# Zeroing first, small loads on ScalarE's queue, six token buffers, picking and convolutions beside the scatters, and one last stage

**Trace summary.** One profiled execution on the slowest core, in us unless ns is written; L12 is line 12 of the kernel. 1 busy time (PEld: TensorE's weight loads), 2 busy tenths in 40 slices (PEclk: granted clock), 3 DMA queues, 4 the chain that ended last, 5 costly groups with the idle time before them and its releaser, 6 DMA issues. The chain is left out here.

```text
span 377.9 us, 5630 instructions; the slowest of 8 cores (366.0 to 377.9 us)
## 1 busy us (share of the span) xinstructions
PE 210.5 (56%) x1613; PEld 171.9 (45%) x1613; DVE 248.0 (66%) x663; ACT 164.2 (43%) x401; POOL 186.3 (49%) x301
## 2 busy tenths in 40 slices
PE   0662050410136970297999999749858835971330
PEld 0461010400014860186888878648746724761220
DVE  5896059650099660089998786438999996693225
ACT  1700029740185440043646555326776853554242
POOL 8310458886788878200000000008887778777520
PEclk9966555555556796589999999887898978695655
DMA  5999599981111111425667767631111111111112
GB/s 143 347 345 257 180 298 314 317 289 40 43 35 35 43 42 36 118 76 166 186 193 207 192 184 195 184 92 43 42 43 42 43 43 42 39 39 49 29 27 85
DMA packets 49137, 48.40 MB, mean 128 GB/s; under 512 B 5268, under 2 KB 40980, under 8 KB 48080
## 3 DMA queue, kind: packets, MB, share of 16 engines
q1 hardware_dynamic: 43824, 39.25, 35.9%
q0 software_dynamic: 4096, 8.40, 7.5%
q10 hardware_dynamic: 1184, 0.35, 0.4%
HBM read 26.03 MB, written 21.95 MB: 127 GB/s over the span
## 5 line engine op out<-in xcount | busy, mean ns | idle before, releaser
L106 POOL DMA_INDIRECT gate_stage<-token_slots,slot x64 | 61.1, 955 | 119.4 <-SPq L788 100.3
L98 POOL DMA_INDIRECT token_slots<-x_parts,slot x64 | 67.1, 1049 | 42.1 <-DMA token_slots<-zero 16.9
L1341 DVE SCALAR_TENSOR_TENSOR gate_stage<-place,bound,gate_stage 128x128 f32<-128x128 f32 x124 | 35.2, 348 | 13.2 <-ACT gate_stage L1310 13.1
L1310 ACT ACTIVATE gate_stage<-ex_up_ps,gate_back 128x512 f32<-128x512 f32 x31 | 21.3, 687 | 50.6 <-PE ex_up_ps L1280 50.6
L88 POOL MEMSET pause<- 128x256 bf16 x128 | 41.6, 325 | 0.1
L1334 DVE COPY gate_stage<-ex_xt_ps 128x1024 f16<-128x1024 f16 x32 | 21.9, 685 | 23.4 <-PE ex_xt_ps L1256 23.4
L1287 PE MATMUL ex_y_ps<-down_stage,gate_stage 128*128 x232 | 33.6, 288 | 0.1
L1256 PE MATMUL ex_xt_ps<-ident,gate_stage 128*128 128x128 f16 x256 | 21.1, 231 | 19.9 <-DMA gate_stage<-token_slots 19.9
L116 ACT ACTIVATE gate_stage<-gate_stage,pick_w 128x128 f32<-128x128 f32 x64 | 19.5, 390 | 27.9 <-DMA gate_stage<-token_slots,slot 27.9
L1287 PEld LDWEIGHTS ex_y_ps<-down_stage,gate_stage 128*128 128x128 f32 x232 | 28.6, 194 | 2.6 <-issue 0.2
L1278 PE MATMUL ex_up_ps<-gate_stage,wg 128*128 128x128 f16 x124 | 26.9, 230 | 4.7 <-DVE gate_stage L1334 3.7
(11 more groups left out here) (267 smaller groups left out, 614.8 us busy)
## 6 DMA issues: line engine op xcount, KB each, us to landing
token_slots<-zero SPq DMA_DIRECT2D x18, 512.0 KB, 12.7
gate_stage<-token_slots SPq DMA_DIRECT2D x34, 256.0 KB, 3.8
token_slots<-gate_stage SPq DMA_DIRECT2D x29, 256.0 KB, 3.0
gate_stage<-in_w_gate_dram SPq DMA_DIRECT2D x4, 1280.0 KB, 17.7
down_stage<-in_w_down_dram SPq DMA_DIRECT2D x4, 1280.0 KB, 32.0
token_slots<-x_parts,slot POOLq DMA_INDIRECT x64
gate_stage<-token_slots,slot POOLq DMA_INDIRECT x64
wg<-in_x_dram SPq DMA_DIRECT2D x2, 256.0 KB, 3.1
```

The lines of the kernel that those rows point to most:

```text
L98: nc.gpsimd.indirect_dma_start(out=m.dram.slots, out_offset=bass.IndirectOffsetOnAxis(ap=m.slot[:, k:k + 1], axis=0), in_=m.x_parts[:, k / ...
L106: nc.gpsimd.indirect_dma_start(out=m.fetched[:, k, :], out_offset=None, in_=m.dram.slot_out, in_offset=bass.IndirectOffsetOnAxis(ap=m.slot ...
L1310: nc.scalar.activation(hidden[g % NH_BUF][:].rearrange("p c t -> p (c t)"), up_ps[g % 2][:], ACT.Silu, scale=m.gate_back[:, 0:1]).then_inc ...
L1341: last = nc.vector.scalar_tensor_tensor(h, m.place[:], m.bound[:, r:r + 1], h, ALU.is_lt, ALU.mult)
```

**Timings so far.**

| what | value |
|---|---|
| time, median of 3 runs | 377.18 us (375.81 to 378.13) |
| time of the profiled execution | 379.67 us |
| its span, slowest core | 377.9 us (cores 366.0 to 377.9) |
| PE, DVE, ACT, POOL busy | 210.5, 248.0, 164.2, 186.3 us |
| 64 scatters / 64 gathers, mean of one | 1,049 ns / 955 ns |
| POOL's resting memset, 128 times, mean of one | 325 ns |
| first and last gather begin | 254.65 us, 354.30 us |
| one tap of a convolution on DVE, 128x256 | 478 ns |
| mean HBM rate over the span | 127 GB/s |

**Task.**

```python
xn = _layernorm(x, axis=-1)
# recurrent branch: two Mamba-2 passes, forward and over the reversed sequence
zxbcdt = u @ Wi.T                      # z 256, xBC 512, dt 4
xBC = silu(conv(xBC) + conv_b)         # 4 taps along the tokens, for each channel
h = h * dA + (dt * x) * B ; y = h . C  # 4 heads of 64, state 128
y = (y + D * x) * silu(z)
y = y * rsqrt(mean(y * y) + 1e-05) * norm_w ;  s = y @ Wo.T
s = (s_forward + s_backward) * 0.5
# expert branch: 160 experts of width 64, the best 8 for each token
probs = sigmoid(xn @ router_w.T + expert_bias)
top_w, top_idx = top_k(probs, 8) ;  top_w = 2.5 * top_w / (sum(top_w) + 1e-09)
routed = sum over the 8 of top_w * (silu(xn @ w_gate[e].T) @ w_down[e].T)
g = silu(routed + shared)
return x + s * g
```

**Patch.**

- In `route`, SP issues the token loads and then the zeroing at once. The router's, the bias's and the step width's small loads, and the store and reload of the raw step widths, go to ACT's queue.
- The last 20 of the 64 scatters have no rest (`RESTED = 44`). 2 scatters are in `route` and 20 in `prepare`, 42 beside step 0.
- Picking moves from the expert stage to DVE beside step 0; so do the convolutions of step 1, on PE, ACT and DVE.
- The expert stage has six input buffers in place of four.
- `write_out` is gone: its work stands at the end of the block of steps 1 to 3. The normaliser is computed after 58 gathers, the last six gathers follow it, and the output is stored by tile (eight stores of 64 KB in place of four of 128 KB). Tiles 5 to 7 of the fetched rows are weighed and summed there, tile 7 by eight multiply-adds on DVE.

```diff
@@ -56,7 +56,7 @@
 FIRST_STEPS = 1
-LAG, NX = 2, 4
+LAG, NX = 2, 6
 NCH = 4
 CH = NE * INTER // NCH
@@ -67,10 +67,14 @@
 ZGROUPS = 2
 ZCHUNKS = NGROUPS // ZGROUPS
-IN_ROUTE, IN_PREPARE = 3, 30
+IN_ROUTE, IN_PREPARE = 2, 20
 KEY_BITS = 15
+UNITS_LATE = 4 * (NSS - FIRST_STEPS)
+LAST_PART = 6
+RMS_AT = 58
+RESTED = 44
 class Memory:
@@ -97,7 +101,8 @@
             nc.gpsimd.wait_ge(m.slots_done, k // TOP + 1)
         nc.gpsimd.indirect_dma_start(out=m.dram.slots, out_offset=bass.IndirectOffsetOnAxis(ap=m.slot[:, k:k + 1], axis=0),
                                      in_=m.x_parts[:, k // TOP, :], in_offset=None).then_inc(m.scattered, 16)
-        rest_pool(nc, m)
+        if k < RESTED:
+            rest_pool(nc, m)
 def gather(nc, m, first, last):
@@ -105,7 +110,7 @@
     for k in range(first, last):
         nc.gpsimd.indirect_dma_start(out=m.fetched[:, k, :], out_offset=None, in_=m.dram.slot_out,
                                      in_offset=bass.IndirectOffsetOnAxis(ap=m.slot[:, k:k + 1], axis=0)
-                                     ).then_inc(m.gathered[k // TOP], 16)
+                                     ).then_inc(m.gathered[k // TOP + (k >= SCATTERS - TOP + LAST_PART)], 16)
         rest_pool(nc, m)
@@ -194,12 +199,6 @@
         def _(sp):
             for h in range(NBLK):
                 sp.dma_start(half(x_sb, h), half(m.dram.x_tiles, h)).then_inc(x_loaded[h], 16)
-            sp.dma_start(router[:], m.dram.router).then_inc(S["params"], 16)
-            sp.dma_start(bias[:], m.dram.expert_bias).then_inc(S["params"], 16)
-            sp.wait_ge(S["w_dt_zero"], 1)
-            for d in range(2):
-                sp.dma_start(w_dt[:, 32 * d:32 * d + NH], m.dram.w_in[d][:, 3 * DI:]).then_inc(S["params"], 16)
-
             def zero_slots(n):
                 part = m.dram.slots[ZGROUPS * GS * n:ZGROUPS * GS * (n + 1), :].rearrange("(p r) d -> p (r d)", p=P)
                 zeros = m.zero[:].bitcast(F16)
@@ -211,17 +210,8 @@
             sp.wait_ge(S["zero_ready"], 1)
             for n in range(ZCHUNKS):
                 zero_slots(n)
-            sp.wait_ge(S["dt_copied"], NBLK)
-            sp.dma_start(m.dram.dt_scratch, dt_raw).then_inc(S["dt_stored"], 16)
             for d in range(2):
                 sp.dma_start(m.w_stage[:, d, :], m.dram.w_in[d][:, 0:3 * DI]).then_inc(m.w_in_loaded, 16)
-            sp.wait_ge(S["dt_stored"], 16)
-            for d in range(2):
-                for h in range(NH):
-                    first = TILES * (NH * d + h)
-                    sp.dma_start(m.raw[first:first + TILES, :],
-                                 m.dram.dt_scratch[32 * d + h].rearrange("(c t) -> c t", t=P)
-                                 ).then_inc(m.decays_loaded, 16)
             for w in range(2):
                 for c in range(NCH):
                     sp.dma_start(m.staged[w][:, c * CH:(c + 1) * CH], m.dram.w_experts[w][:, c * CH:(c + 1) * CH]
@@ -324,6 +314,11 @@
         @block.scalar
         def _(act):
+            act.dma_start(router[:], m.dram.router).then_inc(S["params"], 16)
+            act.dma_start(bias[:], m.dram.expert_bias).then_inc(S["params"], 16)
+            act.wait_ge(S["w_dt_zero"], 1)
+            for d in range(2):
+                act.dma_start(w_dt[:, 32 * d:32 * d + NH], m.dram.w_in[d][:, 3 * DI:]).then_inc(S["params"], 16)
             for t, dram in ((m.bias_rows, m.dram.dt_bias), (m.a_log, m.dram.a_log), (m.carries, m.dram.carries)):
                 act.dma_start(t[:], dram).then_inc(m.decays_loaded, 16)
             act.dma_start(m.shared[:, 0, 0:INTER], m.dram.w_gate_shared).then_inc(m.shared_loaded, 16)
@@ -345,6 +340,15 @@
                 act.wait_ge(S["dt_ready"], h + 1)
                 nc.scalar.activation(dt_raw[:, BLK * h:BLK * (h + 1)], dt_ps[0:36, :], ACT.Copy
                                      ).then_inc(S["dt_copied"], 1)
+            act.wait_ge(S["dt_copied"], NBLK)
+            act.dma_start(m.dram.dt_scratch, dt_raw).then_inc(S["dt_stored"], 16)
+            act.wait_ge(S["dt_stored"], 16)
+            for d in range(2):
+                for h in range(NH):
+                    first = TILES * (NH * d + h)
+                    act.dma_start(m.raw[first:first + TILES, :],
+                                  m.dram.dt_scratch[32 * d + h].rearrange("(c t) -> c t", t=P)
+                                  ).then_inc(m.decays_loaded, 16)
         @block.vector
         def _(dve):
...
@@ -826,6 +830,9 @@
         S = {n: sem(n) for n in names.split()}
         block = ctx.enter_context(nc.Block(no_gpsimd_drain=True))
+        def convolves(s, last):
+            return s[0] + 1 < NSS and (convolve or not last)
         def supersteps(eng, prologue, slot, epilogue):
             prologue()
             for f in range(s_from, s_to):
@@ -956,7 +963,7 @@
                 if not (last and j == UPS - 1):
                     sn, jn = next_unit(s, j)
                     decays(sn, jn)
-                if not last:
+                if convolves(s, last):
                     for T in beside_unit(s, j):
                         conv.product(pe, T)
                 if not (last and j == UPS - 1):
...
@@ -1055,6 +1062,8 @@
                 square(LAST, UPS - 1)
                 copy_t(LAST, UPS - 1)
                 out(LAST, UPS - 1)
+                if finish:
+                    finish.scalar(act, S)
             supersteps(act, prologue, slot, epilogue)
@@ -1117,16 +1126,16 @@
                 if not (last and j == UPS - 1):
                     sn, jn = next_unit(s, j)
                     front(sn, jn)
-                if not last:
+                if convolves(s, last):
                     conv.other_taps(dve, beside_unit(s, j)[0])
                 middle(s, j)
                 beside(UPS * (s[0] - s_from) + j, dve)
-            supersteps(dve, prologue, slot, lambda: None)
+            supersteps(dve, prologue, slot, lambda: finish.vector(dve, S) if finish else None)
         @block.gpsimd
         def _(pool):
-            pool_program(pool)
+            pool_program(pool, S)
         @block.sync
         def _(sp):
...
@@ -1158,18 +1167,13 @@
         x_t = [carve([2, GS], F16) for _ in range(2)]
         hidden = [carve([GROUP, P]) for _ in range(NH_BUF)]
         y = [carve([GROUP, DM]) for _ in range(NY)]
-        order, key = carve([TILES, NE]), carve([TILES, NE])
-        key_hi, key_lo = (sb(n, [P, SCATTERS]) for n in ("key_hi", "key_lo"))
-        bits_hi, bits_lo = (sb(n, [P, SCATTERS], I32) for n in ("bits_hi", "bits_lo"))
         xt_ps = [ps(f"xt_ps{k}", [P, 2, GS], F16) for k in range(2)]
         up_ps = [ps(f"up_ps{k}", [P, GS]) for k in range(2)]
         y_ps = [ps(f"y_ps{k}", [P, GS]) for k in range(2)]
-        conv = Convolutions(nc, m, ps, sb("conv_sums", [P, 2 * SS])[:])
-        pairs, first_conv = range(CONVS // 2), CONVS * FIRST_STEPS
         loaded = [sem(f"x_loaded{k}") for k in range(NX)]
         stored = [sem(f"y_stored{k}") for k in range(NY)]
-        names = "picking turned xt_copied up_ready silu_done masked y_ready y_copied"
+        names = "turned xt_copied up_ready silu_done masked y_ready y_copied"
         S = {n: sem(n) for n in names.split()}
         block = ctx.enter_context(nc.Block(no_gpsimd_drain=True))
...
+class Picks:
+    def __init__(self, nc, m, sb, sem):
+        self.sem, self.count, self.at = sem, 0, 0
+        V = nc.vector
+        order, key = (m.scratch[:, TILES * NE * k:TILES * NE * (k + 1)].rearrange("p (j e) -> p j e", e=NE) for k in range(2))
+        key_hi, key_lo = (sb(n, [P, SCATTERS], F32) for n in ("key_hi", "key_lo"))
+        bits_hi, bits_lo = (sb(n, [P, SCATTERS], I32) for n in ("bits_hi", "bits_lo"))
+        bits, key_bits = m.picked[:].bitcast(I32), key.bitcast(I32)
+        low = (1 << KEY_BITS) - 1
+        by_tile = m.pick_w[:].rearrange("p (j k) -> p j k", k=TOP)
+        expert_no = m.expert_no[:].unsqueeze(1).broadcast_to([P, TILES, NE])
+        wnorm = m.wnorm[:].unsqueeze(2).broadcast_to([P, TILES, TOP])
+        def eight(keys):
             for j in range(TILES):
+                last = V.max(keys[:, TOP * j:TOP * (j + 1)], key[:, j, :])
+            return last
+        def as_integers():
+            V.tensor_copy(bits_hi[:], key_hi[:])
+            return V.tensor_copy(bits_lo[:], key_lo[:])
+        def without_expert():
+            V.tensor_scalar(bits_hi[:], bits_hi[:], low, KEY_BITS, ALU.bitwise_and, ALU.logical_shift_left)
+            return V.tensor_scalar(bits_lo[:], bits_lo[:], low, None, ALU.bitwise_and)
+        self.calls = [
+            lambda: V.tensor_tensor(order, m.mask[:], expert_no, ALU.mult),
+            lambda: V.tensor_scalar(key_bits, bits, KEY_BITS, None, ALU.logical_shift_right),
+            lambda: V.tensor_tensor(key, order, key_bits, ALU.add),
+            lambda: eight(key_hi),
+            lambda: V.tensor_scalar(key_bits, bits, low, None, ALU.bitwise_and),
+            lambda: V.tensor_tensor(key, order, key_bits, ALU.add),
```

(199 more changed lines are left out.)

6 lines of the change are left out of this document (removed).

**Effect.** The kernel now needs 7.8% less time.

The kernel takes 347.51 us (median of 4 runs, 346.05 to 348.82) against 376.64 us for the kernel before on the same chip: a ratio of 0.922, 95% interval 0.917 to 0.927, so 29.1 us less. The profiled execution's cores span 339.2 to 344.1 us. Now and then one execution of any of these kernels is slow on single cores: the times here leave such executions out, and medians over the cores keep out core 0 of the profiled execution of before, whose experts' stretch took 96.0 us against 87.8 to 91.2 us on the other seven.

What follows compares the result with a forecast made beforehand. The scatters were taken to bound the experts' start and TensorE the expert stage. Gains of 18 us before the experts, 8 in them and 4 at the end sum to 30: from 377 to 347 us, 8 times in 10 between 337 and 359.

Steps and rivals of the forecast that it cites:

- The scatters gate the experts, before and after: Before the experts: all 64 scatters must land before a token is read; TensorE waits 16.8 us, in both kernels.
- They end 18 us sooner: Scatters: 20 fewer rests give 12 us, the 4.22 us gap goes, zeroing ends 1 to 2 us sooner; sum 18 us.
- The prepare block closes near 76 us, the recurrence starts 25 us sooner and ends at 136 to 140 us with 24 us more VectorE work: Prepare block and first recurrent stage: 20 scatters there allow the earlier start; the stage ends at 136 to 140, not 142 us.
- The expert stage has TensorE busy for 76 of 98 us and stays near that limit, so it wins 8 us; six buffers add little: Expert stage: about 24 us of VectorE work leaves, but TensorE, busy 75.57 of 98 us, limits the gain to 8 us.
- The end wins 4 us, as six gathers wait for the last square: Kernel's end: output work, 12 us before, overlaps the last gathers, but six gathers wait for the last square; gain 4 us.
- The other side, 381 us, with the swollen first stage as the limit and no gain in the experts: Routing held up by scatters without rests and competing loads, first stage swollen by 24 us of VectorE; slower: chance 0.02.

**Why the total was right and its terms were not.**

The forecast was 347 us and 347.5 us was measured. The sum held by luck, since its errors cancelled: 18, 8 and 4 us were forecast for the stretch up to the experts, the experts, and the end; 1.4, 15.5 and 12.4 us came.

The main cause of the measured outcome is in two places. The expert stage shrank by 15.5 us, from 90.2 to 74.7 us, because each group has less to do and its tokens are there in time: with the picking and convolutions put back it took 86.1 us, with four buffers put back 85.0 us. The last stretch shrank by 12.4 us, from 123.3 to 110.9 us, above all because ScalarE no longer waits for gathers inside the recurrence: with the tiles weighed as early as before it took 119.1 us.

- *The scatters gate the experts, before and after.* Right. TensorE still waited 17.1 us for the first tokens, and all engines but GpSimd were idle from 142 to 158 us.
- *They end 18 us sooner.* This step failed: the last scatter came 1.5 us sooner and the experts began 1.4 us sooner. The 20 rests, counted at 0.61 us each (12 us), were worth 6.3 us: the scatter behind a missing rest still has 0.30 us of idle before it. The zeroing ended 1.9 us later, not 1 to 2 us sooner: with the loads moved back behind and before it the first scatter started at 40.2 us instead of 42.5 us. The gap between the first two blocks did shrink, from 4.2 to 1.0 us on the slowest core of each kernel. Against this, the 64 scatters themselves grew from 66.8 to 70.0 us in sum (10 instead of 6 of them took over 1.2 us; with the picking and convolutions taken away from beside them it was 67.2 us and 6), and GpSimd waited 3.4 us at the end of the prepare block, now that another engine ends it, against 1.0 us.
- *The prepare block closes near 76 us, the recurrence starts 25 us sooner and ends at 136 to 140 us with 24 us more VectorE work.* The mechanism was right, the size off: the block closed at 85.5 us, 16.6 us sooner (slowest core of each kernel). Its scatters had ended at 81.8 us, and SyncE, which has its own work in this block, still issued the reload of the decay tables from 82.3 to 84.3 us. It had issued them at 81.9 us in the kernel before too, where the 30 scatters hid it, and the forecast did not count it. VectorE ended the recurrence at 139 us. The earlier start makes room for the moved work and wins nothing beyond that: with 30 scatters back in that block the recurrence ended after the last scatter and the experts began 5.9 us later.
- *The expert stage has TensorE busy for 76 of 98 us and stays near that limit, so it wins 8 us; six buffers add little.* This step failed twice over; the stage won 15.5 us. The 98 us read held 16.7 us of idle time before the experts. And the busy time taken as a limit held waits: a matmul's row is some 0.22 us long or longer, while the next matmul starts 0.06 to 0.12 us behind its start. On one core TensorE's busy time in the stage fell from 79.1 to 68.9 us, and its turns from one kind of matmul to the next (transposition, up-projection, down-projection) from 20.2 to 9.7 us in sum, counted from start to start. With picking and convolutions put back VectorE was busy for 18.0 us more (24 were forecast), the turns took 16.0 us, most of the rise where TensorE waits for VectorE's copies, and the stage took 11.4 us more. With four buffers in place of six the turns took 18.4 us, TensorE and its weight loads met 16 late loads behind the first group's, with six 2, and the stage took 10.4 us more.
- *The end wins 4 us, as six gathers wait for the last square.* This step failed in its wait: the last square began at 314.9 us, 10 us before GpSimd came to the normaliser at 325.0 us, so nothing waited. The forecast read the 10.3 us that GpSimd had stood idle as the recurrence's own length. It was in good part ScalarE's queue: 27.9 us of waits for gathers stood in the middle of its units. The trace of before showed them, and no term of the forecast used them. Moving the weighing of the tiles back, and nothing else, brought 14.9 us of such waits and 9.35 us of idle GpSimd at the normaliser.
- *The other side, 381 us, with the swollen first stage as the limit and no gain in the experts.* It did not come: that stage ended at 139 us, 13 us ahead of the last scatter on the same core. Its condition came near: with 30 scatters back in the prepare block that stage was the limit, though the experts kept their gain.

**What to carry to other kernels.**

An instruction that waits for a DMA, placed in the middle of an engine's fixed order, holds all that stands behind it: when a stage seems to be as long as its work, look first at what its less busy engines waited for inside it; here 2.4 us of weighing stood behind waits of up to 8.7 us. Price a removed pause by what the next instruction still has to wait without it, not by the whole distance. Do not take TensorE's busy time for a floor: look at the distance between the starts of its matmuls, where short waits show. And where two limits lie close to each other (a load that is just in time, an engine that is just busy), do not add up their single effects: here each cost 10 to 11 us when it alone was undone, and the two together had won 15.5 us.

**What the runs showed of the hardware.**

The scatters grew longer beside some of VectorE's instructions and not beside others. VectorE in the kernel after, timeline:

```profile
111.31 1.48 DVE L1359 TENSOR_TENSOR gate_stage<-mask,expert_no 128x1280 f32<-128x1280 bf16 x1
112.83 0.83 DVE L1360 TENSOR_SCALAR gate_stage<-picked 128x1280 int32<-128x1280 int32 x1
...
125.23 2.44 DVE L769 SCALAR_TENSOR_TENSOR s_conv_sums<-s_u_ps,conv_w,s_conv_sums 128x256 f32<-128x256 f32 x6
```

and POOL at that time:

```profile
111.33 2.44 POOL L102 DMA_INDIRECT token_slots<-x_parts,slot  x1 [0.28 <-POOL pause L92]
```

This scatter took 2.44 us instead of 0.97 us and ended at 113.77 us, 0.11 us behind VectorE's second instruction. The one at 125.93 us, beside convolution taps that read PSUM and one tile of SBUF, took its usual 0.97 us. With the picking and the convolutions taken away from the scatters again, their sum fell from 70.0 to 67.2 us and the long ones from 10 to 6. The Trainium skill's page "SBUF — State Buffer", section "Who interferes with whom", says that VectorE and GpSimd share a pair of ports: against a VectorE instruction in a two-port mode, whichever engine issues first holds the pair for its whole instruction and blocks the other, and a VectorE instruction with two inputs in SBUF contends with a GpSimd instruction that reads SBUF. The long scatters and the taps agree with that; which of the ports was at issue no run here shows.

GpSimd also stood still, for 1.8 to 2.1 us, before its 29th and its 57th scatter, in every kernel here and on every core. Here, in the kernel after:

```profile
97.31 1.74 POOL L102 DMA_INDIRECT token_slots<-x_parts,slot  x1 [1.77 <-issue]
...
143.68 0.97 POOL L102 DMA_INDIRECT token_slots<-x_parts,slot  x1 [2.11 <-issue]
```

What it waited for no run shows. As both kernels have it, it is no part of the difference.

The zeroing began sooner and ended later. SyncE issued its 18 stores from 1.8 to 26.5 us (the longest issue 3.39 us) on core 4, against 3.9 to 24.7 us (1.45 us) before, and the first scatter, which waits for the last store, came 1.9 us later. With the small loads back on SyncE it came at 40.2 us again. Two things changed with that order: the small loads now stand beside the stores, and SyncE, which no longer waits for the step widths' store, issues the 10 MB of experts' weights from 30.3 us on, while the zeroing is still landing, against 41.7 us before and 43.3 us with the small loads back (core 4 each). Either may have delayed the stores; they were not run apart.
